# Two value products at one place in the score stream, instead of one at each of two places

## The diff under test

For steps 0 to 39, `values(s)` of an even s no longer stands at its own place but at that of step s+1, directly ahead of `values(s+1)`: two value products back to back, 20 such pairs. The even product comes four score tiles later than before, with the rows between them going ahead of it. The last eight steps (40 to 47) keep a place each. No instruction is added or removed, and no buffer, wait or operand is changed.

```diff
+PAIRED = (QUADS - 1) * NST + 4
...
 PV_AT = [end + (PV_LAG if end < WIDE_FROM + WIDE else WIDE_LAG) for end in range(QUAD, QUADS * NSC + 1, QUAD)]
+
+PV_STEPS = {}
+for _s in range(QUADS * NST):
+    PV_STEPS.setdefault(PV_AT[_s | 1 if _s < PAIRED else _s], []).append(_s)
...
-            s = 0
             for n in range(QUADS * NSC):
                 for k in ROWS_BEFORE[n]:
                     row(k)
                 if n in SPARE_AT:
                     project_qk(SPARE_AT[n])
-                if n == PV_AT[s]:
+                for s in PV_STEPS.get(n, ()):
                     values(s)
-                    s += 1
                 score(n)
-            while s < QUADS * NST:
-                values(s)
-                s += 1
+            for at in sorted(PV_STEPS):
+                if at >= QUADS * NSC:
+                    for s in PV_STEPS[at]:
+                        values(s)
```

## The computation

```python
qkv = jnp.einsum('bsd,ndh->bnsh', x, W_qkv)
q, k, v = jnp.split(qkv, 3, axis=-1)
attn = jnp.einsum('bnqh,bnkh->bnqk', q, k) * scale
mask = -10000000000.0 * (1.0 - jnp.tril(jnp.ones((S, S))))
attn = jax.nn.softmax(attn + mask, axis=-1)
out = jnp.einsum('bnqk,bnkh->bnqh', attn, v)
```

## The kernel as it stood

| quantity | value |
|---|---|
| time, median of 3 runs (range) | 235.61 us (235.32 to 237.11) |
| the profiled execution: time, span of its slowest core | 237.02 us, 235.3 us |
| TensorE busy | 205.2 us (87%) |
| VectorE busy | 162.7 us (69%) |
| ScalarE busy | 125.2 us (53%) |
| GpSimd busy | 75.9 us (32%) |
| chain of work that ended last, by engine | PE 54%, DVE 20%, ACT 8%, DMA 7%, POOL 5%, issue 4%, ACTq 1% |

### Its profile

How to read it: one execution, slowest core, us unless ns; L and a number is a source line. 1 busy time by engine, 2 the same in 40 slices (tenths; PEclk the granted TensorE clock), 3 DMA queues, 4 the chain that set the end, 5 groups by cost and what they waited for, 6 DMA issues and landing times.

```text
span 235.3 us, 3655 instructions; the slowest of 8 cores (231.4 to 235.3 us)
## 1 busy us (share of the span) xinstructions
PE 205.2 (87%) x1205; PEld 100.9 (43%) x1205; DVE 162.7 (69%) x459; ACT 125.2 (53%) x280; POOL 75.9 (32%) x120
## 2 busy tenths in 40 slices
PE   7776998888899999999999998999977999998940
PEld 6223753332333333233332332232346777776730
DVE  3045779786877869878698781164886477677984
ACT  1131421445577768777687788995088362314211
POOL 1051470515625122145221453157355201102143
PEclk9997989999999999999999999999999799999995
DMA  5834393311733923100031001230200000001011
GB/s 92 200 108 107 75 258 97 94 39 41 209 93 86 313 121 50 49 7 0 2 53 42 8 3 20 43 84 5 41 0 4 0 0 0 22 3 46 3 67 45
DMA packets 14605, 14.90 MB, mean 63 GB/s; under 512 B 4903, under 2 KB 12423, under 8 KB 14327
## 3 DMA queue, kind: packets, MB, share of 16 engines
q1 hardware_dynamic: 12929, 12.68, 20.6%
q0 software_dynamic: 736, 1.41, 2.5%
q10 hardware_dynamic: 921, 0.57, 1.1%
HBM read 5.80 MB, written 1.15 MB: 30 GB/s over the span
## 4 chain that ended last, share of the span: by engine, by line
PE 54%; DVE 20%; ACT 8%; DMA 7%; POOL 5%; issue 4%; ACTq 1%; POOLq 0%
PE ps_o L845 12%; DVE shown L667 10%; PE ps_m L812 10%; PE ps_s L866 8%; PE ps_h L1389 6%; DMA causal<-const_d 5%; PE ps_y L1429 4%; ACT probs L630 4%; PE ps_o L761 3%; PE ps_s L775 2%; PE ps_t L1429 2%; PE ps_k L1414 1%; DMA ks<-parts 1%; PE ps_o L775 1%; PE ps_m L866 1%
## 5 line engine op out<-in xcount | busy, mean ns | idle before, releaser
L667 DVE CUSTOM_DVE_ANT_0 shown<-ps_m,causal 128x640 bf16<-128x640 f32 (+3 forms) x96 | 80.7, 886 | 19.0 <-PE ps_m L812 18.7
L630 ACT ACTIVATE probs<-ps_s 128x512 f32<-128x512 f32 (+3 forms) x171 | 77.3, 513 | 28.5 <-PE ps_s L866 27.3
L812 PE MATMUL ps_m<-ks,qs 96*128 96x512 bf16 (+3 forms) x192 | 46.5, 330 | 7.9 <-DVE mx L667 5.1
L866 PE MATMUL ps_s<-qs,ks 99*128 99x512 bf16 (+3 forms) x171 | 47.3, 331 | 0.8 <-ACT probs L630 0.7
L554 POOL TENSOR_SCALAR_AFFINE_SELECT probs<-probs 128x512 f32<-128x512 f32 x32 | 20.3, 635 | 75.1 <-ACT probs L630 75.1
L845 PE MATMUL ps_o<-probs,vq 128*32 128x512 f32 (+3 forms) x384 | 40.7, 497 | 2.2 <-ACT probs L630 1.2
L866 PEld LDWEIGHTS ps_s<-qs,ks 99*128 99x128 bf16 x171 | 15.1, 97 | 40.2 <-ACT probs L630 28.7
L812 PEld LDWEIGHTS ps_m<-ks,qs 96*128 96x128 bf16 x192 | 16.5, 98 | 25.7 <-DVE mx L667 14.3
L1389 PE MATMUL ps_h<-xm,ffn_weights 128*128 128x256 f32 (+1 forms) x100 | 23.4, 371 | 0.4 <-ACT hid L1133 0.4
L1389 PEld LDWEIGHTS ps_h<-xm,ffn_weights 128*128 128x128 f32 x100 | 16.7, 199 | 3.5 <-DVE xm L1228 0.6
L1133 ACT ACTIVATE hid<-ps_h,ffn_weights 128x256 f32<-128x256 f32 (+1 forms) x20 | 8.5, 429 | 14.9 <-PE ps_h L1389 14.9
(11 more groups left out here) (118 smaller groups left out, 257.8 us busy)
## 6 DMA issues: line engine op xcount, KB each, us to landing
ffn_weights<-ffn_d SPq DMA_DIRECT2D x1, 1555.0 KB, 10.9
qs<-parts SPq DMA_DIRECT2D x12, 128.0 KB, 2.4
ks<-parts SPq DMA_DIRECT2D x12, 128.0 KB, 2.4
x_t<-x_t_d SPq DMA_DIRECT2D x4, 256.0 KB, 9.2
x_rows<-x_rows_d SPq DMA_DIRECT2D x1, 1024.0 KB, 7.8
qs<-parts SPq DMA_DIRECT2D x14, 64.0 KB, 2.4
ks<-parts SPq DMA_DIRECT2D x14, 64.0 KB, 2.2
heads_in<-o_sb SPq DMA_DIRECT2D x12, 64.0 KB, 2.5
```

The source lines that it names most:

```text
L630: act.activation(probs[:, (NST * j + st) % PB, h, 0:width], score_bank(n)[:, 0:width], ACT.Exp, scale=SCALE)\
L667: taken = dve.tensor_tensor_reduce(out=shown[:, k % 2, i * CHUNK:i * CHUNK + width], in0=unit[:, i * CHUNK:i * CHUNK + width], in1=causal[ ...
L812: return pe.matmul(out, qs[0:TROWS, c, j * QUAD + h, q], ks[0:TROWS, kc, j * QUAD + h, 0:wide], start=start, stop=stop)
L866: pe.matmul(score_bank(n)[:, 0:width], ks[0:MROWS, kt // CT, j * QUAD + h, kt % CT * P:(kt % CT + 1) * P], qs[0:MROWS, c, j * QUAD + h, of ...
```

## A guess before measuring

TensorE was taken as the limit of the score stream, though not by far (busy 14.41 of 15 us). Fifteen pairs at 0.24 us save 3.6 us, about 2.3 taken back, so 1.3 us less: 234.3 us, range 232.0 to 236.6.

## Timing with the edit

Change in run time: +1.2%.

The changed kernel is slower: ratio of its time to the kernel before 1.0119, 95% interval 1.0064 to 1.0173, about 2.8 us. The profiled execution took 238.7 us, its slowest core 236.9 us (before 237.02 and 235.3).

The account below looks back on a forecast made before the run.

Parts of the forecast that it names:

- The saving: Score stream: second value product of a pair skips about 0.15 us fixed and 0.09 us entry, 0.24 us a pair.
- the loss set against it: Score stream: coarser order starves ScalarE and bunches rows for VectorE; about 2.3 us of the 3.6 us saving taken back.
- the 15 pairs that it counted: Score stream: TensorE waits for other things early on, so 15 of 20 pairs save, 3.6 us instead of 4.8.
- its strongest other side: Each pair starves ScalarE or VectorE 0.4 us: 8 us against 4.8 saved, 238.8 us; slower by over 1% given 0.14.
- up to three full banks when a pair begins: At a 512-column pair: ScalarE has at most 3 x 0.598 = 1.79 us of work against about 1.85 us.
- nearly full in the wide steps: Step from 98.85 to 101.42: exponentials 2.39 of 2.57 us, so ScalarE can't make up gaps; some 0.2 us a pair lost.
- rows in a bunch would meet full buffers: Score stream: VectorE, busy 82% with two row buffers, meets bunched early rows with full buffers; no separate size given.

## Looking back

### Why the prediction was wrong

Forecast were 234.3 us, 1.3 us less than before; measured was a ratio of 1.0119 (1.0064 to 1.0173), about 2.8 us more.

**Main cause.** TensorE works off one fixed list. While it makes two value products in a row it gives neither ScalarE a score nor VectorE a row; at one such pair both stood idle for nearly 1.5 us in one piece (ScalarE 0.72 and 0.61 us at the same two products standing alone). Scores and rows then come in a bunch, faster than either engine empties its few buffers (three score banks, two row buffers), and TensorE waits. On the chip the pairs made a quad of the score stream (four heads, 12 steps, six pairs) 1.26 us longer, 30.66 instead of 29.40. With VectorE's work halved the pairs still made it 1.05 us longer, with ScalarE's work halved 1.17 us, so relief of either engine alone does not free TensorE. With both halved the pairs made it 0.13 us shorter, and with both at a quarter 0.95 us shorter, the whole kernel then 1.6% faster with pairs than without (ratios to the kernel before 0.9387 and 0.9541). TensorE's own list, its weight loads and the places of its products were the same in all these paired kernels, so the loss does not lie in them; it lies in the two consumers.

**The saving was sized rightly.** The prediction read a fixed 0.24 us for each turn from scores to value products and back, which the second product of a pair would not pay. Two products of 512 columns took 1.85 us from start to next start, against two times 0.99 to 1.00 us and an entry gap of 0.09 us for single ones: 0.22 to 0.24 us. The value products' busy time fell from 40.7 to 36.6 us.

The Trainium skill, "TensorEngine Tiling (Array Packing)", under "Tiling Modes", says that changing the tiling mode, and not just the tile, drains TensorE. The trace agrees in so far as a turn from scores, which use all 128 columns of the array, to value products, which use 32 each, and back costs 0.22 to 0.24 us. The scores are also bf16 and the products f32, and no run here tells which of the two differences costs the time.

**The step that failed is the loss set against it.** The prediction saw that the consumers would starve, but took back only 2.3 us for it, 0.15 us for each of the 15 pairs that it counted. In one quad of six pairs the saving is 6 x 0.24 = 1.44 us, yet the quad grew by 1.26 us, so 2.7 us of new waiting came in, 0.45 us a pair. Over the whole stream 20 x 0.24 = 4.8 us were saved and it grew by 3.2 us: 8.0 us of new waiting, 0.40 us a pair. That is the 0.4 us a pair, 8 us in all, which the prediction gave to its strongest other side, at 238.8 us; it put slower by over 1% at 0.14.

**Why that step failed.** It took ScalarE to have up to three full banks when a pair begins, 1.79 us of work against 1.85 us of pair. It had far less. In the six pairs of one quad ScalarE ran out of scores between 0 and 0.82 us after the pair had begun, and at the pair of two 512-column products it then stood idle for 1.46 us. The prediction also read ScalarE as nearly full in the wide steps, with 2.39 us of exponentials in a step of 2.57 us; but the four tiles scored in that time were three of 512 columns and one of 128, and ScalarE spent 1.91 us on such four. A bank count says how far TensorE may run ahead, not how far it is ahead. Here TensorE was the engine that the others waited for, and little lay in the banks.

**What the prediction saw of VectorE, it left without a price.** It said that rows in a bunch would meet full buffers. The waits of TensorE on VectorE that the profile shows grew from 0.9 to 2.5 us over two quads, and from 1.0 to 3.6 us where ScalarE's work had been halved; those on ScalarE grew from 0.5 to 1.3 us. So this part weighs no less than ScalarE's.

**Early pairs.** The prediction counted 15 of the 20 pairs because TensorE also waits for other things early on. But the first two pairs lost too: from the ninth score of the stream, just ahead of them, to the score behind the second pair it took 16.43 us instead of 15.45, 0.98 us more. The six pairs between 127 and 154 us neither lost nor won (3.35 us behind at the start, 3.28 at the end). There the rows run out and the scores go over from three to seven banks; which of the two stopped the loss was not tried.

### What to carry to other kernels

Where one engine feeds two others through a few buffers and all three have much to do (here 96%, 82% and 75% busy), the order of its list is a resource: a turn saved by putting like work together is paid for by the consumers' idle time, so set the length of the burst (here 1.85 us) against what lies filled in the buffers when it begins (here at most 0.82 us of work for ScalarE), not against how many there are. Such busy shares do not mean that the first engine alone is the limit. And test a coupled limit by relieving both consumers together; relief of one left or moved the wait, and would have acquitted both here.

### What the runs showed that had not been expected

TensorE's list could run in 27.72 us a quad (four heads of the score stream) with single products, as it did with both consumers' work at a quarter, and takes 29.40: halving VectorE's maxima alone brought it to 27.96, halving ScalarE's exponentials alone only to 29.25. Before the change VectorE was thus the nearer limit, worth 1.4 us a quad, though it was idle for 2.6 of the 15 us from 90 to 105 us.

The waits of TensorE in the profile are lower bounds. A shown matmul carries a tail of about 0.16 us in which the next can start (a score of 512 columns is shown with 0.39 us and followed after 0.23), so short waits vanish: behind a pair three scores of 128 columns took 0.86 us where two took 0.12 us in the kernel before (so about 0.18 us for three), and 0.26 us of the 0.68 lost are shown. Distances from start to start show the rest.
